# Head attentions of a perceiver: row sums one step later, three exponential buffers, and output copies at the head of ScalarE's step

## The diff under test

In the first head attention the exponentials get a third buffer and the reciprocals a second. VectorE sums a tile's rows one step after the exponentials, before it waits for GpSimd's folded heads of the tile ahead, and every later part of that tile moves back a step, on TensorE too. In both attentions ScalarE copies the attention output of the tile of three steps ago at the head of its step, where it did so after the exponentials and, in the second attention, after the copies of the transposed exponentials. In the second attention the transposes of the output go to bank `psP[0]`, into which the value products are written, and no longer to `psP[1]`. VectorE's parts become functions of their own.

```diff
...
         identb = sb("identb", [P, P], BF16)
         causal = sb("causal", [P, HPC, SEQ], BF16)
         D = [sb(f"D{i}", [P, HEADS, SEQ]) for i in range(2)]
-        E = [sb(f"E{i}", [P, HEADS, SEQ]) for i in range(2)]
-        mx, sm, rs = (sb(n, [P, HEADS]) for n in ("mx", "sm", "rs"))
+        EB = 3 if shared else 2
+        E = [sb(f"E{i}", [P, HEADS, SEQ]) for i in range(EB)]
+        mx, sm = (sb(n, [P, HEADS]) for n in ("mx", "sm"))
+        rs = [sb(f"rs{i}", [P, HEADS]) for i in range(2)]
         if shared:
             v = sb("v", [P, TILES, HID])
             pbar = sb("pbar", [P, 2, SEQ])
...
                     last.then_inc(s_kbp, 1)
                 for T in range(TILES if shared else 0):
                     pool.wait_ge(s_rs, T + 1)
-                    e = E[T % 2]
-                    link(pool.tensor_tensor(e[:, :, :], e[:, :, :], rs[:, :].unsqueeze(2).broadcast_to([P, HEADS, SEQ]),
-                                            ALU.mult))
+                    e = E[T % EB]
+                    link(pool.tensor_tensor(e[:, :, :], e[:, :, :],
+                                            rs[T % 2][:, :].unsqueeze(2).broadcast_to([P, HEADS, SEQ]), ALU.mult))
                     for half in (8, 4, 2):
                         last = pool.tensor_tensor(e[:, 0:half, :], e[:, 0:half, :], e[:, half:2 * half, :], ALU.add)
                         if half > 2:
...
                     last.then_inc(s_p, 1)
                 def tail(k, T):
-                    if k == 1 and shared:
+                    if k == 2 and shared:
                         pe.wait_ge(s_a, T + 1)
                         if T:
                             pe.wait_ge(s_ae, T)
                         pe.transpose(psT[0][:, 0:P], pbar[:, :, :].rearrange("p a k -> p (a k)"),
                                      ident[:, :]).then_inc(s_b, 1)
-                    elif k == 1:
+                    elif k == 1 and not shared:
                         pe.wait_ge(s_E, T + 1)
                         for g in range(2):
                             if T:
...
                                                     E[T % 2][:, 8 * g + 2 * j:8 * g + 2 * j + 2, :].rearrange(
                                                         "p h k -> p (h k)"), ident[:, :])
                             last.then_inc(s_b, 1)
-                    elif k == 2 and shared:
+                    elif k == 3 and shared:
                         pe.wait_ge(s_pe, n + T + 1)
                         pe.wait_ge(s_ae, T + 1)
                         if T:
...
                             last = pe.matmul(psT[1][:, c * P:(c + 1) * P], v[:, T, c * P:(c + 1) * P], pbT[:, :],
                                              start=True, stop=True)
                         last.then_inc(s_o, 1)
-                    elif k == 2:
+                    elif k == 2 and not shared:
                         pe.wait_ge(s_ae, 2 * T + 2)
                         if T:
-                            pe.wait_ge(s_o, T)
+                            pe.wait_ge(s_oe, T)
                         else:
                             pe.wait_ge(s_pe, n + NV)
                             pe.wait_ge(s_vd, NV)
...
                         last.then_inc(s_be, 1)
                     elif k == 3 and not shared:
                         pe.wait_ge(s_o, T + 1)
-                        if T:
-                            pe.wait_ge(s_oe, T)
-                        if T >= 2:
-                            pe.wait_ge(s_fe, T - 1)
                         for c in range(HC):
-                            last = pe.transpose(psP[1][:, c * P:(c + 1) * P], Os[:, c * P:(c + 1) * P], ident[:, :])
+                            last = pe.transpose(psP[0][:, c * P:(c + 1) * P], Os[:, c * P:(c + 1) * P], ident[:, :])
                         last.then_inc(s_D2, 1)
                     elif k == 4 and not shared:
                         pe.wait_ge(s_oe, T + 1)
...
                             last = pe.matmul(psP[1][:, HID:2 * HID], oT[:, c, :], out_w[:, c, :],
                                              start=(c == 0), stop=(c == HC - 1))
                         last.then_inc(s_f, 1)
-                    elif k == 3 and shared:
+                    elif k == 4 and shared:
                         pe.wait_ge(s_oe, T + 1)
                         if T:
                             pe.wait_ge(s_fe, T)
...
                     act.wait_ge(s_D, T + 1)
                     if T >= 2:
-                        if shared:
-                            act.wait_ge(s_a, T - 1)
-                        else:
+                        if not shared:
                             act.wait_ge(s_b, 2 * T - 2)
-                    act.activation(E[T % 2][:, :, :], D[T % 2][:, :, :], ACT.Exp, scale=scale).then_inc(s_E, 1)
+                        elif T >= 3:
+                            act.wait_ge(s_a, T - 2)
+                    act.activation(E[T % EB][:, :, :], D[T % 2][:, :, :], ACT.Exp, scale=scale).then_inc(s_E, 1)
                 if not shared:
                     exps(0)
...
                         act.wait_ge(s_p, n + g + 1)
                         act.activation(*latent_rows(g, 0), ACT.Copy).then_inc(s_pe, 1)
+                def outputs(T, bank):
+                    act.activation(oT[:, :, :].rearrange("p c t -> p (c t)"), bank[:, 0:HID], ACT.Copy).then_inc(s_oe, 1)
                 for step in range(TILES + 4):
-                    for k, T in steps(step):
-                        if k == 0:
-                            if shared or T:
-                                exps(T)
-                            if shared:
-                                act.wait_ge(s_p, n + T + 1)
-                                act.activation(v[:, T, :], psP[1][:, 0:HID], ACT.Copy).then_inc(s_pe, 1)
-                        elif k == 1 and not shared:
-                            if T:
-                                act.wait_ge(s_be, T)
-                            for g in range(2):
-                                act.wait_ge(s_b, 2 * T + g + 1)
-                                act.activation(AT[:, 4 * g:4 * g + 4, :].rearrange("p j q -> p (j q)"), psT[g][:, :],
-                                               ACT.Copy).then_inc(s_ae, 1)
-                        elif k == 2 and shared:
-                            act.wait_ge(s_o, T + 1)
-                            if T:
-                                act.wait_ge(s_f, T)
-                            act.activation(oT[:, :, :].rearrange("p c t -> p (c t)"), psT[1][:, 0:HID],
-                                           ACT.Copy).then_inc(s_oe, 1)
-                        elif k == 3 and not shared:
-                            act.wait_ge(s_D2, T + 1)
-                            if T:
-                                act.wait_ge(s_fe, T)
-                            act.activation(oT[:, :, :].rearrange("p c t -> p (c t)"), psP[1][:, 0:HID],
-                                           ACT.Copy).then_inc(s_oe, 1)
+                    T = step - 3
+                    if 0 <= T < TILES:
+                        act.wait_ge(s_o if shared else s_D2, T + 1)
+                        if T:
+                            act.wait_ge(s_f, T)
+                        outputs(T, psT[1] if shared else psP[0])
+                    T = step
+                    if T < TILES:
+                        if shared or T:
+                            exps(T)
+                        if shared:
+                            act.wait_ge(s_p, n + T + 1)
+                            act.activation(v[:, T, :], psP[1][:, 0:HID], ACT.Copy).then_inc(s_pe, 1)
+                    T = step - 1
+                    if 0 <= T < TILES and not shared:
+                        if T:
+                            act.wait_ge(s_be, T)
+                        for g in range(2):
+                            act.wait_ge(s_b, 2 * T + g + 1)
+                            act.activation(AT[:, 4 * g:4 * g + 4, :].rearrange("p j q -> p (j q)"), psT[g][:, :],
+                                           ACT.Copy).then_inc(s_ae, 1)
             @block.vector
             def _(dve):
...
                     s3 = [psS[T % 2][c][:, :].rearrange("p (h k) -> p h k", h=HPC) for c in range(HC)]
                     dve.wait_ge(s_s, T + 1)
-                    if T and not shared:
+                    if T:
                         dve.wait_ge(s_D, T)
                     for c in range(HC):
                         last = dve.tensor_reduce(mx[:, c * HPC:(c + 1) * HPC], s3[c], AX.X, ALU.max)
...
                         dve.wait_ge(s_p, 8 + g + 1)
                         dve.tensor_copy(*latent_rows(g, 1)).then_inc(s_vd, 1)
+                def quotients(T):
+                    dve.wait_ge(s_be, T + 1)
+                    outs = psP[0][:, 0:PAIRS * VW].rearrange("p (j w) -> p j w", w=VW)
+                    link(dve.reciprocal(rsx[:, :, :], outs[:, :, 2 * DH:VW]))
+                    if T:
+                        dve.wait_ge(s_D2, T)
```

(83 more changed lines are left out.)

## What the kernel has to compute

```python
# first head attention: the value row is shared by the heads
q = (x @ W_q).reshape(B, S, 16, 16); k = (x @ W_k).reshape(B, S, 16, 16)
v = x @ W_v
scores = (jnp.einsum('bqhd,bkhd->bhqk', q, k) + causal_mask) * SCALE
probs = jax.nn.softmax(scores, axis=-1)
out = jnp.einsum('bhqk,bkd->bqd', probs, v) @ W_o    # sums over heads, too

# second head attention: keys and values from the latent rows, per head
scores = jnp.einsum('bhqd,bhkd->bhqk', qh, kh) * inv_sqrt_d
attn = jax.nn.softmax(jnp.where(causal, scores, min), axis=-1)
out = jnp.einsum('bhqk,bhkd->bhqd', attn, vh).transpose(0, 2, 1, 3).reshape(b, sq, H) @ Wout.T
```

## The kernel as it stood

| what | value |
|---|---|
| time, median of 3 runs | 1501.8 us (1501.48 to 1505.71) |
| the profiled execution's own time | 1502.11 us |
| its span | 1500.4 us |
| TensorE busy | 1324.8 us, 88% |
| VectorE busy | 862.4 us, 57% |
| ScalarE busy | 702.8 us, 47% |
| GpSimd busy | 888.4 us, 59% |
| exponentials of the first head attention, first and last start | 718.0 and 761.7 us |
| output copies of the second head attention, first and last start | 1069.5 and 1103.0 us |

### One profiled run, no edit

How to read it: one execution, slowest core, us unless ns; L and a number is a source line. 1 busy time by engine, 2 the same in 40 slices (tenths; PEclk the granted TensorE clock), 3 DMA queues, 4 the chain that set the end, 5 groups by cost and what they waited for, 6 DMA issues and landing times. The chain is left out here.

```text
span 1500.4 us, 21370 instructions
## 1 busy us (share of the span) xinstructions
PE 1324.8 (88%) x7256; PEld 981.1 (65%) x7256; DVE 862.4 (57%) x1658; ACT 702.8 (47%) x1298; POOL 888.4 (59%) x562
## 2 busy tenths in 40 slices
PE   6699999999999999977759999987845499999998
PEld 5477777776777777655336888863532267888886
DVE  4677777777777777514663333345568963333333
ACT  0477776776777666501224333332326153333332
POOL 1189999999999999933544555533000135555553
PEclk8799999999999999989979999996878699999999
DMA  9000000001100000000012343410000013434341
GB/s 290 23 1 23 23 23 23 24 27 35 29 25 23 23 23 1 1 1 28 1 42 71 105 115 105 122 35 19 1 29 0 33 55 111 118 103 121 99 123 56
DMA packets 48463, 79.19 MB, mean 53 GB/s; under 512 B 3868, under 2 KB 31788, under 8 KB 47952
## 3 DMA queue, kind: packets, MB, share of 16 engines
q1 hardware_dynamic: 48368, 77.98, 17.9%
HBM read 76.58 MB, written 1.38 MB: 52 GB/s over the span
## 5 line engine op out<-in xcount | busy, mean ns | idle before, releaser
L708 DVE TENSOR_REDUCE la_nm<-la_psS 128x1 f32<-128x400 f32 (+1 forms) x512 | 287.7, 573 | 64.1 <-PE la_psS L462 39.4
L539 POOL TENSOR_TENSOR la_PS<-la_PS,la_PT 128x1024 f32<-128x1024 f32 x128 | 303.7, 2373 | 14.5 <-ACT la_PT L647 0.5
L647 ACT ACTIVATE la_PT<-la_psE 128x512 f32<-128x512 f32 x384 | 228.4, 600 | 155.8 <-PE la_psE L486 140.8
L1319 POOL TENSOR_TENSOR f_hlo<-f_h,f_hhi 128x512 fp32r<-128x512 f32 x116 | 150.5, 1299 | 232.2 <-ACT f_hhi L1505 232.2
L1653 DVE TENSOR_TENSOR f_t<-f_psU,f_cw 128x512 f32<-128x512 f32 x104 | 72.0, 692 | 281.6 <-PE f_psU L1379 281.6
L1505 ACT ACTIVATE f_hhi<-f_h 128x512 fp32r<-128x512 f32 x116 | 73.4, 633 | 254.4 <-DVE f_h L1657 239.2
L462 PE MATMUL la_psS<-la_KThi,la_Q 128*128 128x400 f32 (+1 forms) x512 | 177.4, 369 | 8.5 <-DVE la_Q L699 6.3
L498 PE MATMUL la_psV<-la_PT,KV 128*64 128x256 f32 x1536 | 184.5, 383 | 0.0
L485 PE MATMUL la_psE<-la_Q,la_KThi 128*128 128x512 f32 (+1 forms) x416 | 168.0, 404 | 2.0 <-issue 2.0
L486 PE MATMUL la_psE<-la_Qm,la_KTlo 128*128 128x512 f32 (+1 forms) x416 | 164.9, 396 | 0.0
L498 PEld LDWEIGHTS la_psV<-la_PT,KV 128*64 128x64 f32 x1536 | 104.8, 137 | 62.6 <-issue 16.0
(11 more groups left out here) (326 smaller groups left out, 2486.1 us busy)
## 6 DMA issues: line engine op xcount, KB each, us to landing
f_Wraw<-in_f_stream SPq DMA_DIRECT2D x58, 384.0 KB, 4.4
f_cw<-f_combine SPq DMA_DIRECT2D x86, 256.0 KB, 4.0
raw<-in_ctx SPq DMA_DIRECT2D x16, 768.0 KB
lw_wq<-in_wq SPq DMA_DIRECT2D x1, 2048.0 KB, 19.2
lw_wo<-in_woT SPq DMA_DIRECT2D x1, 2048.0 KB, 23.3
f_cw<-f_combine SPq DMA_DIRECT2D x4, 448.0 KB, 3.7
lw_wkcq<-in_wkcqT SPq DMA_DIRECT2D x1, 1536.0 KB, 13.3
f_cw<-f_combine SPq DMA_DIRECT2D x4, 384.0 KB, 3.6
```

Source lines behind the costliest of these rows:

```text
L539: pool.tensor_tensor(s[:, 1:3, :], s[:, 1:3, :] if n else t[:, 0:2, :], t[:, 2 + 2 * n:4 + 2 * n, :], ALU.add).then_inc(s_add, 1)
L647: act.activation(weights_of(qt, kt), psE[kt % 3][0:rows(kt), :], ACT.Exp).then_inc(s_ex, 1)
L708: dve.tensor_reduce(nm[:, k, c:c + 1], psS[c % 2][:, 0:min(b, KEYS) - a], AX.X, ALU.max).then_inc(s_mx, 1)
L1319: pool.tensor_tensor(hlo[blk][:, :], h[blk][:, :], hhi[blk][:, :].bitcast(F32), ALU.subtract).then_inc(s_hlo, 1)
```

## On the chip

Faster: a run takes 1.1% less time than it did.

The kernel takes 1486.3 us (median of 4 runs, 1483.42 to 1488.2) against 1503.16 us before (4 runs): a ratio of 0.9885 with a 95% interval of 0.986 to 0.991, or 16.9 us less. The profiled execution took 1484.93 us with a span of 1483.2 us, 17.2 us under the one before.

A forecast was written before the change was run, and what follows sets the result against it. The prediction took the turns of GpSimd and VectorE to bound the first attention and TensorE the second. Savings of 6 and 7.3 us, together 13.3 us, gave a forecast of 1488.5 us, range 1482 to 1495.

The forecast's parts named there:

- the two mechanisms: First attention: row sum ahead of the wait for GpSimd; second: transposes in the value bank and output copy first; together 13.3 us.
- one term: First attention: seven steps save 7 x 1.1 = 7.7 us, first scaling 1.6 us later; counted as 6 us.
- the other too large: Second attention: TensorE's 1.12 us wait for the output copy goes; 7 x 1.1 = 7.7 us, counted as 7.3.
- mean and reciprocal: First attention: only these stay between two GpSimd scalings; idle becomes 1.82 minus about 1.25 us, a step about 5.15 us.
- the first of GpSimd's scalings would come later: First attention: the second tile's maximum and subtraction go before the first row sum, so the first scaling comes 1.6 us later.
- The allowance for TensorE at a low clock: First attention: TensorE needs more where its clock is low, so a step averages 5.3 us in place of about 5.15.
- the last steps can wait for the copy: Second attention: without scores, the last steps can wait for the output copy, so 7.3 of 7.7 us count.
- The way to slower: Second loop: TensorE's clock falls to half, five full steps grow some 3 us each, time 1510 us; slower by over 0.3% 0.02.

## Review

### Why the prediction was right, and where its terms were off

**The time.** Forecast were 1488.5 us, 13.3 us less than the 1501.8 us known then; measured were 1486.3 us, 16.9 us less than the 1503.16 us of the kernel before, which had one more run by then. The direction, the two mechanisms and the range (1482 to 1495 us) held. The loops of the two attentions lost 7.0 and 6.3 us between the profiled executions, together 13.3. That this equals the forecast sum is luck, as one term was too small (6 us counted) and the other too large (7.3 us).

**Main cause, first attention (7.0 us).** VectorE's row sum stood in the round trip between it and GpSimd, which set the length of a step: GpSimd idled 1.82 us between two tiles, and now idles 0.62. A kernel with the later row sum alone, with the old number of buffers, the copy not moved ahead and the second attention as before, had the same step of 5.22 us and a loop of 50.6 us, against 50.8 for the whole change and 57.8 before. The prediction took "mean and reciprocal" as what stays between two of GpSimd's tiles; that is what the trace shows.

**The size of that term.** The prediction took 5.3 us for a step on average (5.15 us, and the rest for TensorE at a low clock), so 7.7 us saved in seven steps, took off 1.6 us as the first of GpSimd's scalings would come later, and counted 6 us. The scalings came 5.26 us apart on average (722.0 to 758.8 over seven), so 7 x 1.14 = 8.0 us, less 1.5 us for the later start (the first scaling comes 4.2 us after the first exponentials, 2.7 before): 6.5. The other 0.5 us is at the end, which the prediction left out: 9.8 us from the last scaling to the next stage in place of 10.3. The allowance for TensorE at a low clock was used in part: one early step was 5.36 us long, where VectorE waited 0.93 us for a transpose behind matmuls at half clock (0.50 from 729.1 to 732.0). A later one was 5.41 us for a reason that the trace doesn't show: the reciprocal began 0.38 us after the mean, not 0.21.

**Main cause, second attention (6.3 us).** TensorE's transposes of the output waited for ScalarE's copy of the output before it: 1.12 us in five of seven steps, 1.17 us in the first and 1.67 us in the last, 8.4 us in all. With the change a step with scores is 4.97 us in place of 6.10, and TensorE is busy all through it. With this attention changed alone the loop took 35.5 us, as with the whole change. The early copy alone was not enough: with the copy first but in the old bank, it waited for VectorE's residual addition, and such a step took 5.58 us. The Trainium skill, page "PSUM — Partial Sum Buffer", section "PSUM bank collisions raise a hardware error", asks for semaphores by bank and quadrant, "not by address"; that is why a copy of one half of a bank is made to wait for an addition that reads the other half. The trace agrees as far as the wait goes: the copy stood 3.27 us until the addition released it, and began 0.10 us after it ended. What happens without the semaphore no run here shows.

**The term that was mis-sized.** In this loop the prediction reckoned 7.7 us and counted 7.3, as "the last steps can wait for the copy": 0.4 us for those waits. They were larger. Once no scores are left, the value products follow the output products directly and stand still until the copy has emptied the bank that they share; in the trace of the changed kernel:

```profile
1073.67 1.13 PE L985 MATMUL x_psP<-x_vblk,x_AT 128*64 128x34 f32 x32 [0.62 <-ACT x_oT L1076]
...
1077.75 1.13 PE L985 MATMUL x_psP<-x_vblk,x_AT 128*64 128x34 f32 x32 [0.62 <-ACT x_oT L1076]
...
1081.83 1.13 PE L985 MATMUL x_psP<-x_vblk,x_AT 128*64 128x34 f32 x32 [0.62 <-ACT x_oT L1076]
```

Three times 0.62 are 1.9 us given back, not 0.4. And the last transposes still wait 0.81 us, now for VectorE's quotients. The old waits of 8.44 us less 1.86 and 0.81 are 5.8, beside 6.3 measured. In four other executions with the old code of this attention the loop took 41.2 to 41.3 us and not 41.8, which makes the gain 5.7 to 5.8; in the first profile the value products had begun 1.6 us after the start of the loop, where the unchanged kernel, profiled again, shows 1.1.

**What the prediction had no term for.** Another 4.0 us lay in the second attention ahead of its loop, where nothing was changed: 43.6 us at a mean granted clock (the share of its full clock that TensorE was given) of 0.63 before, 39.6 us at 0.76 after. That the earlier start of the stage brings this is not borne out: with the first attention changed alone the stretch took 39.4 us although it began 1.7 us later than before, and the unchanged kernel, profiled twice more, took 39.6 us at 0.76 and 41.5 us at 0.71. It varies from execution to execution with the clock, and whole times vary too: in 25 runs the unchanged kernel went from 1498.77 to 1509.04 us. Whether the change has a small typical effect on that clock, too, stays open: the three profiles with the first attention changed show 39.4 to 39.6, the five without it 39.6 to 43.6, which leans that way, but eight profiles are too few to tell. Whole times don't settle it either: with the first attention changed alone the kernel took 11.8 us less, but the interval (6.6 to 13.1 us) holds the 7 us of that attention's loop as well.

**The way to slower.** The prediction's strongest way to a slower kernel, TensorE at half clock all through the second loop and a time of 1510 us, did not come: that loop kept a granted clock of 1.00 throughout.

### What to carry to other kernels

Where two engines pass a tile back and forth, list what stands between one's end and the other's next start, and move out what needs nothing from the round trip: 1.2 us of row sum per step was worth 1.17, and no further buffer was needed for it. A wait for a small copy can come from the order of its engine and from the bank that it shares, and removing one alone may leave half of it (0.61 us of 1.13 a step here); the last steps of a pipeline need a look of their own, since what hid the copy in the middle has run out there. Before a few microseconds between two profiles are put down to a change, compare stretch by stretch and profile the old kernel again: 4 us of the 17 between the two profiles here came from a stretch with no edit in it.

### What the runs showed of the hardware

TensorE's granted clock differs between executions of one program by enough to matter: in the stretch ahead of the second loop, of whose matmuls 168 to 180 were recorded, the mean was 0.63, 0.71 and 0.76 in three executions of the kernel before, with 43.6, 41.5 and 39.6 us. Within the stretch it is at one of two levels, 0.50 or 1.00, apart from slices in which it changes; from the kernel before (window, length, busy us of TensorE, its weight loads, VectorE, ScalarE and GpSimd, granted clock, DMA share, GB/s):

```profile
1008.00:1011.00 3.00, 0.58 (x6) 0.34 (x4) 1.56 (x3) 0.31 (x1) 0.00 (x0) 1.00 0.00 0
1011.00:1014.00 3.00, 0.00 (x0) 0.00 (x0) 2.97 (x16) 0.97 (x1) 0.00 (x0) 0.70 0.66 204
1014.00:1017.00 3.00, 0.89 (x3) 0.55 (x3) 2.52 (x13) 0.21 (x1) 0.00 (x0) 0.50 0.31 102
...
1056.00:1059.00 3.00, 3.00 (x28) 1.02 (x24) 1.34 (x3) 0.00 (x0) 0.00 (x0) 0.50 0.00 0
1059.00:1062.00 3.00, 3.00 (x32) 1.65 (x28) 2.82 (x5) 1.74 (x3) 0.00 (x0) 0.83 0.00 0
```

The Trainium skill, page "TensorE: Matmul & The Clock Gate", section "What's actually happening", states that the slow level is the default and that activity releases it; the trace agrees in that the clock had fallen from 1.00 to 0.50 when TensorE began the layer norm's transposes after 7.53 us of idling, and that it rose again, within the slice from 1059 to 1062 us, after TensorE had been busy at 0.50.
